# Attention and feed-forward layer on eight cores: row sums by pairwise additions, first loads in turn, and another order and store for the last tiles

**Profiler page.** How to read it: one execution, slowest core, us unless ns; L and a number is a source line. 1 busy time by engine, 2 the same in 40 slices (tenths; PEclk the granted TensorE clock), 3 DMA queues, 4 the chain that set the end, 5 groups by cost and what they waited for, 6 DMA issues and landing times.

```text
span 2000.1 us, 22137 instructions; the slowest of 8 cores (1983.5 to 2000.1 us)
## 1 busy us (share of the span) xinstructions
PE 1855.8 (93%) x8600; PEld 838.8 (42%) x8600; DVE 607.4 (30%) x640; ACT 388.6 (19%) x571; POOL 123.9 (6%) x240
## 2 busy tenths in 40 slices
PE   2899878789988999999999999999999999999993
PEld 1454323333443444444444444444444444444441
DVE  3530777776785100112101002110010121000246
ACT  1432545544543100000000000000000000000004
POOL 1000110000000000000000000000000000000000
PEclk9999888977898999999999999999999999999997
DMA  9611644212235856455455555554545545545528
GB/s 214 189 64 32 95 71 67 32 22 42 88 123 137 169 74 84 70 80 77 70 84 74 75 83 75 74 77 72 84 71 79 79 68 83 76 72 84 74 32 252
DMA packets 42293, 173.57 MB, mean 87 GB/s; under 512 B 4816, under 2 KB 4944, under 8 KB 37200
## 3 DMA queue, kind: packets, MB, share of 16 engines
q0 software_dynamic: 33408, 121.65, 41.4%
q1 hardware_dynamic: 8784, 50.50, 8.0%
HBM read 276.99 MB, written 16.78 MB: 147 GB/s over the span
## 4 chain that ended last, share of the span: by engine, by line
PE 85%; DVE 6%; DMA 4%; issue 2%; ACT 2%; DVEq 0%; SPq 0%; ACTq 0%
PE ps L468 44%; PE ps L497 21%; PE ps L433 4%; PE ps L422 4%; DVE sm L572 3%; PE ps L355 3%; DMA xt<-x_tiles 3%; PE ps L381 3%; PE ps L397 2%; PE ps L346 2%; PE ps L361 1%; ACT pt L722 1%; DMA x2s<-row 1%; DMA x2r<-x2s 1%; PE ps L410 0%
## 5 line engine op out<-in xcount | busy, mean ns | idle before, releaser
L468 PE MATMUL ps<-qyh,wbf 128*128 128x512 bf16 x4096 | 885.0, 379 | 0.0
L468 PEld LDWEIGHTS ps<-qyh,wbf 128*128 128x128 bf16 x4096 | 400.7, 98 | 482.8
L497 PE MATMUL ps<-wbf,a_sb 128*128 128x512 bf16 x2048 | 442.7, 379 | 0.0
L639 DVE TENSOR_TENSOR a_sb<-silu,ps 128x512 bf16<-128x512 f32 x128 | 88.1, 688 | 786.1 <-PE ps L468 785.6
L497 PEld LDWEIGHTS ps<-wbf,a_sb 128*128 128x128 bf16 x2048 | 200.4, 98 | 241.6
L782 ACT ACTIVATE silu<-ps 128x512 f32<-128x512 f32 x128 | 76.4, 598 | 1118.4 <-PE ps L468 1118.4
L572 DVE TENSOR_REDUCE sm<-pt 128x512 bf16<-128x2048 bf16 (+2 forms) x56 | 211.7, 3798 | 56.1 <-ACT pt L722 54.9
L433 PE MATMUL ps<-wob,qyh 128*128 128x512 bf16 x512 | 135.6, 417 | 7.0 <-ACT row L742 6.0
L655 DVE TENSOR_TENSOR out_tm<-out_tm,ps 128x512 f32<-128x512 f32 x96 | 65.4, 683 | 231.0 <-PE ps L497 229.6
L324 POOL DMA_DIRECT2D wbf<-wgu_pe x128 | 67.5, 528 | 1030.2 <-PE ps L468 641.0
L422 PE MATMUL ps<-h1own,wqr 128*128 128x512 bf16 x384 | 130.2, 426 | 0.4 <-issue 0.3
(11 more groups left out here) (62 smaller groups left out, 719.5 us busy)
## 6 DMA issues: line engine op xcount, KB each, us to landing
wbf<-wgu_pe POOLq DMA_DIRECT2D x128, 512.0 KB, 6.0
wbf<-wd_pe POOLq DMA_DIRECT2D x64, 512.0 KB, 5.9
xt<-x_tiles SPq DMA_DIRECT2D x15, 1024.0 KB, 11.8
wqr<-wq_pe POOLq DMA_DIRECT2D x16, 512.0 KB, 6.1
wob<-wo_t POOLq DMA_DIRECT2D x16, 512.0 KB, 20.1
xo<-x_tiles SPq DMA_DIRECT2D x8, 1024.0 KB, 6.8
x2s<-row SPq DMA_DIRECT2D x8, 1024.0 KB, 8.9
x2r<-x2s SPq DMA_DIRECT2D x8, 1024.0 KB, 13.1
```

The source lines that it names most:

```text
L468: mm = t.matmul(FP[n % 4][part], wbf[w % NRING].ap()[:, c * 128:(c + 1) * 128], _ap(qyh, ts * 8192 + c * 128, [[16384, 128], [2048, 4], [1 ...
L497: mm = t.matmul(DB[tt], a_sb.ap()[:, ic * 1024 + tt * 128:ic * 1024 + (tt + 1) * 128], wbf[w % NRING].ap()[:, i * 512:(i + 1) * 512], star ...
L639: v.tensor_tensor(a_sb.ap()[:, j * 1024 + ts * 512:j * 1024 + (ts + 1) * 512], silu_t[n % 2].ap(), FP[n % 4][1], ALU.mult).then_inc(v_a, 1)
```

**Timings so far.**

| what | value |
|---|---|
| median of 2 runs | 2003.24 us (1991.28 to 2015.19) |
| profiled execution, its own time | 2001.69 us |
| span of its slowest core (core 3) | 2000.1 us |
| spans of the eight cores | 1983.5 to 2000.1 us |
| mean granted TensorE clock | 0.960 to 0.965 of full speed |
| TensorE matmul busy | 1855.8 us (93%) |
| VectorE, ScalarE busy | 607.4 us (30%), 388.6 us (19%) |

**Computes.**

```python
def layer(x, Wq, Wk, Wv, Wo, w_gate_up, w_down):      # x: (4, 2048, 2048) fp32
    x = x + layernorm(attn(layernorm(x), Wq, Wk, Wv, Wo))
    return x + layernorm(ffn(layernorm(x), w_gate_up, w_down))

def attn(x, Wq, Wk, Wv, Wo):       # 16 query heads, 4 key/value heads, head size 128
    q, k, v = heads(x @ Wq.T), heads(x @ Wk.T), heads(x @ Wv.T)
    att = einsum('bkgqd,bkjd->bkgqj', q, k) / sqrt(128)
    # mask: (j <= i and j >= i - 1023) or j < 4, causal
    att = softmax(where(mask, att, -inf))
    return merge(einsum('bkgqj,bkjd->bkgqd', att, v)) @ Wo.T

def ffn(h, w_gate_up, w_down):     # hidden 2048, inner 8192
    gate, up = split(h @ w_gate_up.T)
    return (silu(gate) * up) @ w_down.T
```

**Modification.** It has four parts. The partial row sums of a unit are no longer made by one or two reductions over the score tiles (`sm`), but by adding the first half of the unit's tiles to the second in bf16, once or twice, into one buffer `tq`; the ones-matmul then runs over 1 to 3 remaining tiles and not over 1 or 2. Of the first loads, the weights of V and K wait for one another, the third tile of x waits for a part of them, and the first query weights wait for a product of tile 11. The rows of slots 6 and 7 get buffers of their own and stay on chip, so that 6 of 8 slots go through DRAM, by two buffers and not four. In the last quarter of the down projection the last two column blocks run tile by tile, not the last one, and the last tile is normalised, added and stored in four parts, not two.

Left out of the diff are lines that only put `row_of(s)` in the place of `row[s % 2]`.

```diff
@@ -52,23 +52,18 @@
 LAG = 2
 
 
-def halves_of(u):
+def sums_of(u):
 
     p = ORD[UNITS[u][1]]
-    if p >= 4:
-        return (0, 6), (6, 10)
-    lo = 2 * (3 - p)
-    if p == 0:
-        return None, (6, 8)
-    if p == 1:
-        return None, (4, 8)
-    return (lo, 4), (4, 8)
+    n = min(p + 1, 5)
+    lo = 8 - 2 * n if p < 4 else 0
+    return lo, n, ([0, 1] + list(range(4, n)) if n >= 4 else list(range(n)))
 
 
 
 SUMS = [0]
 for _u in range(32):
-    SUMS.append(SUMS[-1] + (2 if halves_of(_u)[0] else 1))
+    SUMS.append(SUMS[-1] + (2 if sums_of(_u)[1] >= 4 else 1))
 
 
 def chunk_of(i):
@@ -157,7 +152,7 @@
     def A(name, shape, dtype, offset):
         return nc.alloc_sbuf_tensor_at(name, shape, dtype, offset=BASE + offset)
 
-    R0, R1, R2, R3, R4, R5, R6, R7 = 0, 32768, 65536, 98304, 131072, 163840, 180224, 206848
+    R0, R1, R2, R3, R4, R5, R6, R7 = 0, 32768, 65536, 98304, 131072, 163840, 180224, 207872
 
     h1oth = A("h1oth", [128, 16384], BF16, R0)
     h1own = A("h1own", [128, 16384], BF16, R1)
@@ -172,11 +167,11 @@
     qyh = A("qyh", [128, 16384], BF16, R3)
     wob = [A(f"wob{c}", [128, 2048], BF16, (R0 if c < 8 else R2) + 4096 * (c % 8)) for c in range(16)]
     pt = [A(f"pt{i}", [128, 5120], BF16, R6 + 10240 * i) for i in range(2)]
-    sm = [[A(f"sm{i}{j}", [128, 512], BF16, R6 + 20480 + 2048 * i + 1024 * j) for j in range(2)]
-          for i in range(2)]
-    zi = A("zi", [128, 512], F32, R6 + 24576)
-
-    row = [A(f"row{i}", [128, 2048], F32, R1 + 8192 * i) for i in range(2)]
+    tq = A("tq", [128, 2560], BF16, R6 + 20480)
+    zi = A("zi", [128, 512], F32, R6 + 25600)
+
+    row = ([A(f"row{i}", [128, 2048], F32, R1 + 8192 * i) for i in range(2)]
+           + [A(f"row{2 + i}", [128, 2048], F32, R4 + 8192 * i) for i in range(2)])
     xo = A("xo", [128, 2048], F32, R1 + 16384)
     h2t = [A(f"h2t{i}", [128, 2048], BF16, R1 + 24576 + 4096 * i) for i in range(2)]
 
@@ -184,8 +179,7 @@
     out_tm = A("out_tm", [128, 16384], F32, R1)
     wbf = ([A(f"wbf{i}", [128, 2048], BF16, R5 + 4096 * i) for i in range(4)]
            + [A(f"wbf{4 + i}", [128, 2048], BF16, R4 + 16384 + 4096 * i) for i in range(4)])
-    x2r = ([A(f"x2r{i}", [128, 2048], F32, R4 + 8192 * i) for i in range(2)]
-           + [A(f"x2r{2 + i}", [128, 2048], F32, R6 + 8192 * i) for i in range(2)])
+    x2r = [A(f"x2r{i}", [128, 2048], F32, R6 + 8192 * i) for i in range(2)]
     silu_t = [A(f"silu{i}", [128, 512], F32, R6 + 16384 + 2048 * i) for i in range(2)]
     bn6r = A("bn6r", [128, 192], F32, R6 + 20480)
 
@@ -200,6 +194,14 @@
     ps = nc.alloc_psum_tensor("ps", [128, 4096], F32).ap()
     ps_bf = ps.bitcast(BF16)
 
+    def row_of(s):
+
+        return row[s % 2] if s < 6 else row[s - 4]
+
+    def parts_of(tt):
+
+        return (2 if tt < 7 else 4), 2 * tt
+
     def bank(b):
         return ps[:, 512 * b:512 * (b + 1)]
 
@@ -213,13 +215,15 @@
     def S(name):
         return nc.alloc_semaphore(name=name)
 
-    d_id, d_msk, d_wv, d_wk, d_wo, d_xo = S("d_id"), S("d_msk"), S("d_wv"), S("d_wk"), S("d_wo"), S("d_xo")
+    d_id, d_msk, d_wo, d_xo = S("d_id"), S("d_msk"), S("d_wo"), S("d_xo")
+    d_wv = [S(f"d_wv{i}") for i in range(4)]
+    d_wk = [S(f"d_wk{i}") for i in range(4)]
     d_x0 = [S(f"d_x0{i}") for i in range(4)]
     d_xt = [S(f"d_xt{i}") for i in range(3)]
     d_wq = [S(f"d_wq{i}") for i in range(4)]
     d_w = [S(f"d_w{i}") for i in range(NRING)]
     d_x2w = [S("d_x2w0"), S("d_x2w1")]
-    d_x2r = [S(f"d_x2r{i}") for i in range(4)]
+    d_x2r = [S("d_x2r0"), S("d_x2r1")]
     d_out = S("d_out")
     g_const = S("g_const")
     v_bn6, v_bn2, v_nm, v_h1t = S("v_bn6"), S("v_bn2"), S("v_nm"), S("v_h1t")
@@ -254,6 +258,8 @@
                         in_=x_in[0, :, 512 * j:512 * (j + 1)]).then_inc(d_x0[j], 16)
         q.dma_start(out=ident.ap(), in_=id16[:, :]).then_inc(d_id, 16)
         for n in range(1, 16):
+            if n == 2:
+                q.wait_ge(d_wv[2], 16)
             if n >= 3:
                 q.wait_ge(v_h1t, n - 2)
             q.dma_start(out=xt[n % 3].ap(), in_=x_in[n, :, :]).then_inc(d_xt[n % 3], 16)
@@ -264,33 +270,36 @@
             if s >= 1:
                 q.wait_ge(v_x2, s)
             q.dma_start(out=xo.ap(), in_=x_in[s, :, :]).then_inc(d_xo, 16)
-            if s >= 1:
-                q.dma_start(out=x2s[s - 1, :, :], in_=row[(s - 1) % 2].ap()).then_inc(d_x2w[(s - 1) % 2], 16)
-        q.wait_ge(v_x2, 8)
-        q.dma_start(out=x2s[7, :, :], in_=row[1].ap()).then_inc(d_x2w[1], 16)
-        q.wait_ge(d_x2w[0], 64)
-        q.wait_ge(d_x2w[1], 64)
+            if 1 <= s <= 6:
+                q.dma_start(out=x2s[s - 1, :, :], in_=row_of(s - 1).ap()).then_inc(d_x2w[(s - 1) % 2], 16)
+        q.wait_ge(d_x2w[0], 48)
+        q.wait_ge(d_x2w[1], 48)
         q.wait_ge(p_u, 1)
-        for tt in range(4):
+        for tt in range(2):
             q.dma_start(out=x2r[tt].ap(), in_=x2s[tt, :, :]).then_inc(d_x2r[tt], 16)
         for tt in range(8):
-            for j in range(2):
-                q.wait_ge(v_fin, 2 * tt + j + 1)
-                q.dma_start(out=x_out[tt, :, 1024 * j:1024 * (j + 1)],
-                            in_=out_tm.ap()[:, tt * 2048 + 1024 * j:tt * 2048 + 1024 * (j + 1)]).then_inc(d_out, 16)
+            n, b = parts_of(tt)
+            w = 2048 // n
+            for j in range(n):
+                q.wait_ge(v_fin, b + j + 1)
+                q.dma_start(out=x_out[tt, :, w * j:w * (j + 1)],
+                            in_=out_tm.ap()[:, tt * 2048 + w * j:tt * 2048 + w * (j + 1)]).then_inc(d_out, 16)
             if tt < 4:
-                q.dma_start(out=x2r[tt].ap(), in_=x2s[tt + 4, :, :]).then_inc(d_x2r[tt], 16)
-        q.wait_ge(d_out, 256)
+                q.dma_start(out=x2r[tt % 2].ap(), in_=x2s[tt + 2, :, :]).then_inc(d_x2r[tt % 2], 16)
+        q.wait_ge(d_out, 288)
 
 
     def gpsimd_program(g):
-        g.dma_start(out=wvb.ap()[:, 0:2048], in_=wv[0, :, :]).then_inc(d_wv, 16)
+        for c in range(2):
+            g.dma_start(out=wvb.ap()[:, 2048 * c:2048 * (c + 1)], in_=wv[c, :, :]).then_inc(d_wv[c], 16)
         g.memset(eps_sb.ap(), EPS).then_inc(g_const, 1)
-        for c in range(1, 4):
-            g.dma_start(out=wvb.ap()[:, 2048 * c:2048 * (c + 1)], in_=wv[c, :, :]).then_inc(d_wv, 16)
         g.memset(ones.ap(), 1.0).then_inc(g_const, 1)
+        for c in range(2, 4):
+            g.wait_ge(d_wv[c - 2], 16)
+            g.dma_start(out=wvb.ap()[:, 2048 * c:2048 * (c + 1)], in_=wv[c, :, :]).then_inc(d_wv[c], 16)
         for m in range(4):
-            g.dma_start(out=wkb.ap()[:, 2048 * m:2048 * (m + 1)], in_=wk[m, :, :]).then_inc(d_wk, 16)
+            g.wait_ge(d_wk[m - 1] if m else d_wv[3], 16)
+            g.dma_start(out=wkb.ap()[:, 2048 * m:2048 * (m + 1)], in_=wk[m, :, :]).then_inc(d_wk[m], 16)
         g.memset(pt[0].ap()[:, 4608:5120], 0.0).then_inc(g_const, 1)
         g.memset(pt[1].ap()[:, 4608:5120], 0.0).then_inc(g_const, 1)
 
@@ -299,6 +308,7 @@
                 g.wait_ge(*wq_used(h - 4))
             g.dma_start(out=wqr[h % 4].ap(), in_=wq[h, :, :]).then_inc(d_wq[h % 4], 16)
 
+        g.wait_ge(p_k1, I1["t", 11, 1] + 1)
         for h in range(8):
             load_wq(h)
         g.wait_ge(p_k1, I1["t", 15, 1] + 1)
@@ -339,7 +349,8 @@
                                      h1t[x % 2].ap()[:, (y * 8 + c) * 128:(y * 8 + c + 1) * 128], ident.ap())
             elif kind == "v":
                 if x == 0:
-                    t.wait_ge(d_wv, 64)
+                    for c in range(4):
+                        t.wait_ge(d_wv[c], 16)
                 t.wait_ge(a_k1, I1["t", x, 1] + 1)
                 src, at = (h1own, x) if x < 8 else (h1oth, x - 8)
                 for c in range(16):
@@ -347,8 +358,8 @@
                                   wvb.ap()[:, c * 512:(c + 1) * 512],
                                   start=(c == 0), stop=(c == 15), skip_group_check=True)
             elif kind == "k":
-                if y == 0 and x == 0:
-                    t.wait_ge(d_wk, 64)
+                if y == 0:
+                    t.wait_ge(d_wk[x], 16)
                 t.wait_ge(a_k1, I1["t", 4 * y + 3, 1] + 1)
                 src, at = (h1own, y) if y < 2 else (h1oth, y - 2)
                 for c in range(16):
@@ -404,11 +415,11 @@
             if USE["z", u]:
                 t.wait_ge(a_r[b], USE["z", u])
             t.wait_ge(v_sum, SUMS[u + 1])
-            two = halves_of(u)[0] is not None
-            if two:
-                t.matmul(RB[b], ones.ap(), sm[u % 2][0].ap(), start=True, stop=False, skip_group_check=True)
-            t.matmul(RB[b], ones.ap(), sm[u % 2][1].ap(), start=not two, stop=True,
-                     skip_group_check=True).then_inc(p_z, 1)
+            tiles = sums_of(u)[2]
+            for j in tiles:
+                mm = t.matmul(RB[b], ones.ap(), tq.ap()[:, 512 * j:512 * (j + 1)],
+                              start=(j == tiles[0]), stop=(j == tiles[-1]), skip_group_check=True)
```

(141 more changed lines are left out.)

**Predicted.** TensorE was taken to bound the kernel: 2003 us - 56.5 (row-sum waits) + 5 (ones-matmuls) - 22 (clock) - 8 (start) - 18 (end) = 1903.5, stated as 1905 us, between 1868 and 1948.

**After the run.** The kernel now needs 7.0% less time.

The changed kernel takes 1862.67 us (median), beside 2014.71 us for the kernel before, measured again with it. The ratio is 0.9298, with a 95% interval of 0.9258 to 0.9338: 7.0% faster. These medians take in some slow executions, in which part of the cores had a lower granted clock; the ratio leaves them out and compares 1990 to 2015 us before with 1860 to 1865 us after.

A forecast was written before the change was run, and what follows sets the result against it.

The forecast's parts named there:

- TensorE's waits for the row sums: Attention: TensorE waited 56.5 us for the sums, 16 times, up to 4.3 us each; all of it goes.
- 24 ones-matmuls more: Attention: the added ones-matmuls, at about 0.22 us each, cost +5 us.
- the lower granted clock: Between 200 and 640 us: TensorE busy 369 us, 328 at late matmuls' rate; 22 of the 41 us come back.
- the first loads in turn: Start: with weights let go in turn the x tiles come sooner, until VectorE's work per tile limits; -8 us, an estimate.
- the tail after the last matmul: End: rows kept on chip and a store in quarters cut 31.6 us to an estimated 13 us; -18 us.
- The row sums fit in their two steps: Attention: the largest new sum, about 2.4 us, should fit in the two steps between scores and ones-matmul.
- The strongest counter-case: Attention held at clock 0.81 throughout, serial first loads starve TensorE 20 us, exponentials wait next: 2010 us; slower: 0.01.

**Why the prediction was right in direction and too small in size.**

The main cause of the gain is that TensorE no longer stands still for the row sums, which cost it the waits and, after them, its clock. Changing the sums alone took the kernel from 1990.5 to 1897.6 us, 93 us; all other parts together, without the sums, took it to 1952.9 us, 37.6 us.

The two profiled executions, 2000.1 and 1858.5 us, differ by 141.6 us. Each term of the sum, as forecast and as these traces show it:

| term | forecast | measured |
|---|---|---|
| TensorE's waits for the row sums | -56.5 us | 57.5 to 5.9 us: -51.6 us |
| 24 ones-matmuls more | +5 us | 24 x 0.215 = +5.2 us |
| the lower granted clock | -22 us | -52.0 us |
| the first loads in turn | -8 us | K products start at 69.3, not 78.2 us: -8.9 us |
| the tail after the last matmul | -18 us | 31.6 to 9.7 us: -21.9 us |
| two waits in the output projection (6.0 and 5.5 us) | not counted | -11.5 us |
| sum | -99.5 us | -140.7 us |

The measured clock term is worked out from TensorE's busy time. The changed kernel's own trace lacks 91 of its 8624 matmuls, so the trace of the same kernel with extra work on VectorE serves: TensorE was busy 1809.0 us there with all 8624, at a clock of 0.998. So 8600 of them need 1809.0 - 5.2 = 1803.8 us; in the kernel before the 8600 took 1855.8 us. About 1 us of lost clock at the start stands in the row of the first loads too.

**The row sums fit in their two steps: right.** The largest sum takes 1.49 us for the first addition and 0.69 us for the second, 2.2 us, forecast as 2.4. No wait of TensorE for VectorE's sums is left. What remains before the ones-matmul is 5.9 us of small waits for ScalarE's copies of matmul results.

**The clock: the step that failed.** The prediction worked out 41 us between TensorE's busy time and its work at full rate in 200 to 640 us, and gave back 22, about half, since near 500 us the clock was 0.81 while TensorE was busy throughout; it took that share as one that stays. It went too: the term measured 52.0 us. The 41 us were also too low. Of the 1524 matmuls in that stretch 96 are transposes of 128 columns, and 128 such transposes took 8.45 us in the changed kernel, 0.066 us each and not 0.215. The work at full rate is then 313 and not 328 us, and the loss 56 us; the granted clock of 0.86 over 369 busy us says 52.

With only the sums changed, the same stage, with more matmuls per us than before, ran at 1.00. Three runs show what lowered the clock. With waits put back by small transfers, and VectorE busy only 30% of the stage, the clock was 0.88, and the kernel took 1942.2 us, 80 us more, of which the waits are about 62 and slower matmuls the rest. With VectorE's work put back (73% busy) and no wait, it was 1.00, and the kernel took 1866.4 us. With the old reductions in an otherwise changed kernel, work and waits together, it was 0.90. So idle TensorE, and not a busy VectorE, lowered the clock. The timeline shows how: after a wait of 4.6 us the matmuls took 0.43 us instead of 0.215 for about 3.3 us, so the wait cost 1.7 us beyond itself.

This agrees with the Trainium skill, "TensorE: Matmul & The Clock Gate", section "What's actually happening": the array's clock is halved when the array idles and released again by activity.

**The level 0.81: its cause is open.** Half rate after a wait is one thing, and a steady 0.81 another. In the profiled execution of the kernel before, matmuls on its slowest core took 0.26 us each through most of 392 to 555 us, for 98 us almost without a pause:

```profile
456.00:554.00 98.00, 97.26 (x395) 41.38 (x394) 67.53 (x58) 47.51 (x69) 0.53 (x1) 0.81 0.30 77
```

In all that core spent some 140 us at this level, and the seven others 116 to 146 us each. That is worth about 27 us (an estimate, 0.19 of 140 us), half of the 52 us. No other trace of this case has such stretches. With the old reductions and their waits kept but the other parts changed (1952.9 us), no core shows a stretch of 6 us at 0.81: TensorE was busy 1832.3 us there, 28.5 us over the 1803.8 at full rate, beside 65.5 us of waits. So the experiments tie 28.5 us of clock to the waits, and the other half of the 52 us only went away with the change. How much of the level each execution has is not known: beside the experiments the kernel before took 1990.5 us, at a mean clock near 0.974 where that profile has 0.961. Against it the whole change gains 128 us, not the 142 us between the two traces.

The Trainium skill, "TensorE: Matmul & The Clock Gate", section "Seeing it yourself", tells of a peak-current limiter that puts a die at 13/16 of full clock once three of its cores run dense matmuls. The level fits the 0.81. The condition does not: from 640 to 1840 us all eight cores ran dense matmuls, in both kernels, with a clock of 1.00. Here the measurement decides.

**The start: right in size.** The x tiles were forecast to come sooner by 8 us; 8.9 us were measured, of which TensorE's waits for normalised tiles are 7.9 (42.0 to 34.1 us). The 8 us were an estimate worked out from no row, so that it came this close is partly luck. The first tile brought almost none of it (22.9 and 22.4 us of wait); the second brought the most, 8.1 and 4.4 us.

**The end: right in size, but not mainly for the reason given.** The prediction put the tail down to a last chain that waits 16.1 us for rows read back from DRAM. That is how long the transfer took; VectorE stood still for it 1.51 us, and on six of the eight cores not at all. In the kernel before VectorE was simply behind: it took up the last product 12.9 us after TensorE's last matmul had ended (1968.5 us). The two rows of the timeline before:

```profile
1981.38 0.68 DVE L655 TENSOR_TENSOR out_tm<-out_tm,ps 128x512 f32<-128x512 f32 x1
...
1988.06 2.36 DVE L677 TENSOR_TENSOR out_tm<-out_tm,x2r 128x1024 f32<-128x1024 f32 x2 [1.51 <-DMA x2r<-x2s]
```

In the changed kernel it took up the last product 0.4 us after the last matmul. That is 12.5 of the 21.9 us, and goes with the two column blocks tile by tile, which kept TensorE busy 23.7 of its last 23.8 us while VectorE kept pace. From there to the last addition it took 9.0 us before and 6.7 us after, and from the last addition to the end of the span 9.7 and 2.6 us. No run took these parts one at a time, so what the rows on chip and the store in four parts are worth each is open.

**Left out: the output projection.** Two TensorE waits of 6.0 and 5.5 us stood in the trace of before and in no term of the sum. The first, for a copy of rows that itself waited 6.7 us for a store of the buffer's earlier rows, is gone on all cores when slots 6 and 7 have buffers of their own, with the old reductions too (0.6 us); with the sums alone changed 4.5 us of it stay. The second, for VectorE's normalised rows, stays at 5.5 us with the old reductions and is gone with the new ones.

**The strongest counter-case fell.** It had the denser stage held at 0.81 from start to end, serial loads starving TensorE, and ScalarE's exponentials as the next wait. The clock was 1.00, the start gained 8.9 us, and ScalarE accounts for 5 to 7 us of waits, none of them for exponentials.

**What to carry to other kernels.**

A wait of the matmul engine costs more than its length: it is followed by matmuls at half rate, here 1.7 us after 4.6 us of idle, 20.9 us of clock beside 65 us of waits where small transfers put them in, and 28.5 us beside 65.5 us with the old reductions. When the granted clock of a stage is low, look first for the waits in it, and count the whole loss in as a possible gain, with the part that no row ties to a wait as the width of the range. To work out that loss, count matmuls of different widths apart. A term for every wait of the engine that bounds the kernel belongs in the sum: the two that were left out here were worth 11.5 us. And read a chain's last transfer by how long an engine stood still for it, not by how long it took.

**What the runs showed of the hardware.**

- A reduction over tiles 1,024 bytes apart is far slower per element than an addition of the same data, and not evenly so: 1.21 us for 1024 elements per partition, 3.63 us for 2048 and 5.43 us for 3072 in the kernel before, beside 1.49 us for an addition of two operands of 2560. That agrees in direction with the Trainium skill, "VectorE: DVE Perf Modes", section "The perf-mode tier table (the rule you actually need)", by which an addition of two bf16 tensors runs in a mode twice as fast and a reduction in none.
- With less loss of clock TensorE waited longer: with the old reductions the waits were 65.5 us at a mean clock of 0.982 and 56.5 us at 0.961. These are two traces of kernels that differ elsewhere too, so this is a reading and not shown; but waits and clock should not be counted as independent terms while another engine sets the pace.
- 76 reductions of 1.2 us on VectorE, with no one waiting, cost the kernel under 5 us (1866.4 beside 1862.7 us).
